# Two exponentials of 512 columns joined into one of 1024 over two neighbouring PSUM banks, in causal attention ahead of a mixture of experts

**Profile.** How to read it: one execution, slowest core, us unless ns; L and a number is a source line. 1 busy time by engine, 2 the same in 40 slices (tenths; PEclk the granted TensorE clock), 3 DMA queues, 4 the chain that set the end, 5 groups by cost and what they waited for, 6 DMA issues and landing times. The chain is left out here.

```text
span 1125.3 us, 33123 instructions
## 1 busy us (share of the span) xinstructions
PE 1006.6 (89%) x10960; PEld 701.3 (62%) x10961; DVE 845.2 (75%) x2678; ACT 707.9 (63%) x1470; POOL 539.6 (48%) x561
## 2 busy tenths in 40 slices
PE   2988999999999999868989979999999999999980
PEld 0444555555555555434545548988999999888970
DVE  5677888888888888888888855567555556998545
ACT  1167778778777778646766755665555555555543
POOL 1124443344444443427888882334666653444333
PEclk9989999999999999979989978999999999999995
DMA  3933323342344323312524322112222223443116
GB/s 106 376 83 106 101 75 90 111 134 72 95 115 125 93 79 90 106 59 86 142 72 127 97 71 56 53 44 57 74 69 71 69 62 92 131 132 104 48 43 168
DMA packets 103559, 109.20 MB, mean 97 GB/s; under 512 B 15664, under 2 KB 84528, under 8 KB 103440
## 3 DMA queue, kind: packets, MB, share of 16 engines
q1 hardware_dynamic: 93840, 88.86, 27.7%
q0 software_dynamic: 8640, 17.97, 4.7%
q10 hardware_dynamic: 960, 0.79, 0.2%
HBM read 58.25 MB, written 44.33 MB: 91 GB/s over the span
## 5 line engine op out<-in xcount | busy, mean ns | idle before, releaser
L1044 ACT ACTIVATE probs<-t_bank 128x512 f32<-128x512 f32 x256 | 153.1, 598 | 155.2 <-PE t_bank L884 103.7
L1201 DVE TENSOR_REDUCE partial_max<-s_bank 128x4 f32<-128x512 f32 x256 | 176.5, 689 | 95.6 <-PE s_bank L890 93.4
L1521 POOL DMA_INDIRECT y_rows<-y_out,y_row x142 | 139.7, 984 | 184.3 <-ACT y_out L1659 173.3
L760 POOL TENSOR_SCALAR_AFFINE_SELECT probs<-probs 128x1024 f32<-128x1024 f32 x128 | 139.8, 1097 | 165.4 <-ACT probs L1044 164.9
L884 PE MATMUL t_bank<-arena 51*128 51x128 bf16 (+2 forms) x1792 | 206.8, 248 | 0.8 <-ACT probs L1044 0.7
L946 PE MATMUL c_bank<-probs,v_aug 128*32 128x128 f32 (+2 forms) x3584 | 186.3, 334 | 5.3 <-POOL probs L760 4.8
L1209 DVE TENSOR_REDUCE partial_max<-s_bank 128x4 f32<-128x512 f32 x256 | 174.3, 681 | 0.0
L1719 PEld LDWEIGHTS y_bank<-w,h_t 128*128 128x128 f32 x1136 | 147.4, 191 | 17.3 <-issue 6.0
L1702 PE MATMUL h_bank<-arena,x_in_t_upper 128*128 x426 | 157.1, 423 | 0.0
L1659 ACT ACTIVATE y_out<-y_bank,y_weight 128x128 f32<-128x128 f32 x142 | 52.2, 367 | 166.7 <-PE y_bank L1719 161.9
L1719 PE MATMUL y_bank<-w,h_t 128*128 x1136 | 150.4, 275 | 3.1 <-ACT h_t L1665 2.3
(11 more groups left out here) (165 smaller groups left out, 1849.9 us busy)
## 6 DMA issues: line engine op xcount, KB each, us to landing
parts<-part SPq DMA_DIRECT2D x96, 128.0 KB, 2.4
arena<-parts SPq DMA_DIRECT2D x128, 96.0 KB
x_in<-x_slots SPq DMA_DIRECT2D x142, 66.0 KB
x_slots<-probs SPq DMA_DIRECT2D x16, 528.0 KB, 6.4
arena<-parts SPq DMA_DIRECT2D x128, 64.0 KB
arena<-y_rows SPq DMA_DIRECT2D x20, 256.0 KB, 3.1
x_t<-in_x_t SPq DMA_DIRECT2D x16, 256.0 KB, 3.3
arena<-parts SPq DMA_DIRECT2D x128, 32.0 KB
```

Of the source, the lines that this page charges most:

```text
L760: pool.affine_select(out=blocks, in_=blocks, compare_op=ALU.is_ge, fill=0.0, base=0, pattern=[[0, PAIR * NT], [1, P]], channel_multiplier= ...
L1044: act.activation(diagonal, t_bank[0][:], ACT.Exp, scale=SCALE).then_inc(t_taken[0], 1)
L1201: nc.vector.tensor_reduce(partial_max[:, half, at, DIAG_CELL::CELLS], s_bank[0][:].rearrange("p (n c) -> p n c", n=NT), AX.X, ALU.max).the ...
L1521: pool.indirect_dma_start(out=y_rows, out_offset=bass.IndirectOffsetOnAxis(ap=y_row[:, t.block(-3):t.block(-3) + 1], axis=0), in_=y_out[t. ...
```

**Starting point.**

| | us |
|---|---|
| time, median of 3 runs (1128.55 to 1130.45) | 1129.6 |
| the profiled execution, its time | 1127.2 |
| the profiled execution, its span | 1125.3 |
| TensorE busy (89%) | 1006.6 |
| VectorE busy (75%) | 845.2 |
| ScalarE busy (63%) | 707.9 |
| GpSimd busy (48%) | 539.6 |

**Computes.**

```
q, k, v = heads(x @ Wq + bq), heads(x @ Wk + bk), heads(x @ Wv + bv)
scores  = q @ k.T / sqrt(8), causal
x1      = layernorm(x + (softmax(scores) @ v) @ Wo + bo)
p       = softmax(x1 @ gate_w + gate_b);  the two largest, scaled to a sum of 1
y       = sum over the two experts of  p_e * ((silu(x1 @ w1_e) * (x1 @ w3_e)) @ w2_e)
out     = layernorm(x1 + y)
```

**Modification.** Banks 0 and 1 become one tensor of 1024 columns, `t_wide`; the former names are its halves. ScalarE waits for the second half to be ready, and one instruction reads both and writes the head's two strips of `probs`. It then raises `t_taken[1]`, for which TensorE waits before it writes either half, and GpSimd before it masks. `t_ready[0]` is no longer waited for by ScalarE, and `t_taken[0]` is no longer raised.

```diff
-    t_bank = [bank(f"t_bank{n}") for n in range(3)]
+
+    t_wide = own.enter_context(nc.psum_tensor("t_wide", [P, 2 * S], F32))
+    t_bank = [t_wide[:, 0:S], t_wide[:, S:2 * S], bank("t_bank2")]
     c_bank = bank("c_bank")
...
         def mask(t, k, h):
 
-            pool.wait_ge(t_taken[0], H * t.batch(k) + h + 1)
+            pool.wait_ge(t_taken[1], H * t.batch(k) + h + 1)
...
                 if not first_t:
-                    pe.wait_ge(t_taken[0], H * b_t + o)
+                    pe.wait_ge(t_taken[1], H * b_t + o)
...
-            diagonal, long, _ = probs_of(h // GROUP, h % GROUP, 1)
...
-            act.wait_ge(t_ready[0], H * b + h + 1)
-            act.activation(diagonal, t_bank[0][:], ACT.Exp, scale=SCALE).then_inc(t_taken[0], 1)
-
+            strips = probs[h // GROUP % 2][:, 0:2 * GROUP * S].rearrange("p (k j t) -> p k j t", k=2, j=GROUP)
             act.wait_ge(t_ready[1], H * b + h + 1)
-            act.activation(long, t_bank[1][:], ACT.Exp, scale=SCALE).then_inc(t_taken[1], 1)
+            act.activation(strips[:, :, h % GROUP, :], t_wide[:].rearrange("p (k t) -> p k t", k=2), ACT.Exp,
+                           scale=SCALE).then_inc(t_taken[1], 1)
```

**Outcome.** The edit cost 1.2% of the run time.

The changed kernel takes 1142.5 us (median of 4 runs, 1142.21 to 1145.47) against 1130.0 us before (4 runs on the same chip, 1128.55 to 1131.35): ratio 1.0119, 95% interval 1.0103 to 1.0135, 12.5 us slower. The profiled execution took 1145.47 us and has a span of 1143.6 us; TensorE is busy 1003.0 us of it, VectorE 843.5, ScalarE 696.9, GpSimd 538.3. No engine got more to do, and ScalarE is busy 11 us less.

A forecast was written before the change was run, and what follows sets the result against it. TensorE was taken to pace the attention, busy 387 of 420 us. Losses of 0.22 + 0.22 + 0.2 = 0.64 us a turn, about 9.6 us over 15 turns, plus perhaps 1 us in the last, gave 1140 us (1133 to 1148).

The forecast's parts named there:

- the rivals of the prediction: Attention: VectorE (358 of 420 us) or GpSimd truly paces the turns, delays vanish in existing waits, about 1130 us; same 0.10.
- That the joined instruction saves little time of its own: ScalarE, each head: two exponentials span 1.09 us, a copy of 1024 columns takes 1.07 us, so little time is removed.
- The two places behind ScalarE's DMA issues: Steps 10 and 2, where ScalarE comes late from issuing DMAs: TensorE reaches the second bank later, 0.22 us lost at each.
- Step 12, with nothing behind the scores: Second bank back at about 313.29, where TensorE resumes at 312.98: 0.3 us, a third may vanish in the normalisation wait.
- the small products that cover the exponential: In most steps of a turn, context products or small products cover the first bank's later return, so no loss there.
- three places: Steps 10, 2 and 12 of each turn, where the later return is not covered: 0.64 us a turn together.
- The end of the attention: Last turn, where only the transposed scores run and the buffering is missed: perhaps 1 us lost.

**Why the prediction held, and which of its terms did not.**

The prediction was 1140 us (1133 to 1148), slower with a chance of 0.85; the kernel takes 1142.5 us, 12.5 us or 1.19% slower.

A turn of the attention handles 16 steps, one per head. Lengths of steps and turns are taken between the starts of VectorE's diagonal maxima, one for each step, as the median of eight turns; that start is the step's mark. A step's exponential gives back the banks that TensorE needs in the next step.

**The main cause.** The first `t` bank comes back later, and TensorE, which sets the pace of the attention, waits for it in four of sixteen steps: its waits for the exponentials rose from 12.2 to 35.9 us, an ordinary turn from 36.24 to 37.25 us. Each half of the change lengthens the turn without the joined instruction and without later masks: with only TensorE's wait moved to the end of the second of two exponentials it took 36.76 us, with only the start of both moved behind the second bank's products 36.94. That TensorE sets the pace is shown by products added to the changed kernel: four a turn in the steps with those waits left the turn at 37.25 us, four in other steps made it 38.01 us. VectorE and GpSimd, the rivals of the prediction, do not hold the turn in those other steps: if one of them did, the second set would have been free too. Nor is it the clock: TensorE's mean granted clock over the span was 0.958 to 0.961 in the four executions after and 0.953 to 0.962 in ten of the kernel before. The waits grew by more than the time, in part because a late first bank takes the place of an earlier wait for the second one: behind step 10's exponential 0.48 us passed before from the first product to the second bank's (308.25 to 308.73), and 0.24 us after (317.14 to 317.38).

**That the joined instruction saves little time of its own** was forecast from 1.09 us for the pair and 1.07 us for a copy of 1024 columns. The trace has 1.02 us for the joined exponential, so 0.07 us a head. That is small, but not nothing: with the changed order of waits and two instructions the kernel took 1155.3 us, 12.8 us more than with the joined one, so the joined instruction is not what makes the change slow. The Trainium skill ("ScalarE: Activation LUTs", section "What ACT_TABLE_LOAD costs") gives an activation with immediate scale and bias as 186 ns plus 0.833 ns per column, and an overlap of about 93 ns between neighbours. By that the pair would take 1.13 us and the joined one 1.04, and the saving would be about 0.09 us, an estimate; the trace has 1.09, 1.02 and 0.07 and agrees in kind.

**The two places behind ScalarE's DMA issues,** steps 2 and 10, where TensorE was to reach the second bank 0.22 us later, were forecast at that price each. They cost 0.33 us (steps 3 to 4) and 0.30 us (steps 11 to 12). The term left out was the later start. The forecast let the exponential behind the DMA issues begin when it always had, and only its end move. But the exponentials of the steps ahead now wait for the second bank too, so the copy of the maxima and the DMA issues behind them slide, and the exponential began 1.82 instead of 1.67 us after the step's mark. With that, and an exponential of 1.02 instead of 1.07 us, the forecast's sum would have been 0.22 + 0.15 - 0.05 = 0.32 us. Moving only the return of the first bank cost 0.22 and 0.17 us in these places, which is what the forecast had reckoned; moving only the start cost 0.22 and 0.16 us.

**Step 12, with nothing behind the scores** that would cover the exponential, was forecast at 0.3 us less a third. TensorE resumes at 321.93, after a wait of 0.25 us, and 0.10 us of it is left two steps later: the wait for ScalarE's normalisation, 0.22 us before, shrank to 0.11 and took up the rest. The way was right, the share that vanishes larger.

**A place was missed.** At step 4 TensorE has four transposes behind the scores, 0.66 us by the row but only 0.53 us from their start to the next product, and the forecast counted them among the small products that cover the exponential. They do not: TensorE waits 0.25 us ahead of the scores of step 5, and step 6 is 0.26 us longer. The prediction's "three places" were four. The transposes and the next product before the change:

```profile
293.63 0.66 PE L823 MATMUL m_bank<-ident,ctx_t 128*128 128x128 f32 x4
294.16 0.39 PE L864 MATMUL s_bank<-above,ident 128*128 128x512 bf16 x1
```

**The end of the attention,** "perhaps 1 us" for the last turn, in which only the transposed scores run, cannot be read from these two traces. TensorE's waits for the exponentials rose there from 0.7 to 2.9 us on the `t` products. But from the last mark to the first product of the experts (at 679.1 us in the profile before, where the attention's last product with `v` ends at about 674 us, not 620) the profiled executions took 42.5 us before and 40.7 after, at mean granted clocks of 0.72 and 0.86.

**The sum.** Per turn 0.33 + 0.26 + 0.30 + 0.10 = 0.99 us, against the 0.64 forecast and the 1.01 of the marks. Fifteen times that would be 15 us, more than the 12.5 measured. The marks show why in part: the first and the last of the turns compared did not get longer at all (-0.2 and 0.0 us), and the two in which the routing runs beside the attention did by 0.6 and 0.8 us. With 11 ordinary turns and these four the sum is 12.3 us. So the forecast had the turn a third short, one place missing, the price of two too low and of one too high, and multiplied it by all 15 turns; that these two errors partly cancel, so that a sum of 10.6 us came out near 12.5, is luck.

**Why the profiles differ by more than the times.** The two profiled spans differ by 18.3 us, 5.8 more than the medians of the times: the profiled execution after lay 3.0 us above its kernel's median, the one before (1127.2 us) 2.8 below. Two places show it. The experts, which the change leaves alone, took 418.3 us from their first product to their last instead of 414.5, with a granted clock of 0.78 instead of 0.91 in their first 20 us. And two of the ordinary turns after took 38.8 and 39.1 us. TensorE's busy time and granted clock around and behind the wait at step 11, which was 1.41, 1.42 and 1.68 us long, in three turns of the changed kernel; the second stretch is in a turn of ordinary length:

```profile
core 0: us, PE busy (x) PEld busy (x) DVE busy (x) ACT busy (x) POOL busy (x), PEclk, DMA share, GB/s
164.50:170.50 6.00, 4.59 (x65) 3.14 (x58) 3.34 (x12) 2.54 (x3) 4.50 (x7) 0.72 0.44 128
276.00:281.00 5.00, 3.55 (x68) 1.96 (x69) 3.96 (x14) 2.69 (x5) 4.07 (x6) 1.00 0.38 110
390.00:396.00 6.00, 4.32 (x54) 3.10 (x54) 3.06 (x12) 2.54 (x3) 4.40 (x7) 0.72 0.30 89
```

The granted clock is 0.72 in the first and the third stretch, a mean of the full 2.4 GHz and the half; a product of 384 columns took 0.52 us behind the wait there and 0.32 us elsewhere. In the same step of the turn before the change (161 to 166 us) it is 1.00. The lost time, 38.8 - 37.25 and 39.1 - 37.25, is 3.4 us. None of the turns 3 to 10 before has such a fall. That the longer wait brings it on is suggested by its place and not shown; it is no part of the 1.01 us, which is a median.

**What to carry to other kernels.**

A joined instruction that reads two single-buffered banks starts with the later one and returns both at its end; before joining, look at each step for what its producer has to do between writing the second bank and writing the first one again, and count only that as cover, from start to start and not by the length of a row. A later start also moves whatever stands behind it in the same engine's order, here a copy and two DMA issues of 1.5 us, so the loss must be followed one step further than the bank. To learn whether the engine with a wait is the one that paces a loop, put the same small piece of work into the wait and beside it: free in both places would say that another engine paces, and free in the one and paid in the other, as here, says that this one does, an answer that no busy share gives.

**What the runs showed of the hardware that was not expected.**

Joining two exponentials of 512 columns saves 0.07 us of 1.09, yet with the late order of waits it was worth 12.8 us over the kernel's 256 heads. And after waits of 1.4 us and more TensorE's granted clock fell in some turns (a mean of 0.72 over 6 us) and stayed at 1.00 in others with a wait as long (1.42 us), at 1.5 to 1.9 us a time.
